# Summing seven second-half score products on VectorE, and a new order of the first outputs

**Profiler page.** How to read it: one execution, slowest core, us unless ns; L and a number is a source line. 1 busy time by engine, 2 the same in 40 slices (tenths; PEclk the granted TensorE clock), 3 DMA queues, 4 the chain that set the end, 5 groups by cost and what they waited for, 6 DMA issues and landing times.

```text
span 84.1 us, 1572 instructions; the slowest of 8 cores (83.1 to 84.1 us)
## 1 busy us (share of the span) xinstructions
PE 79.3 (94%) x570; PEld 70.9 (84%) x570; DVE 62.6 (74%) x97; ACT 43.3 (51%) x106; POOL 57.1 (68%) x64
## 2 busy tenths in 40 slices
PE   4999879999999999999999999999999999999970
PEld 4776769999999998899999998897787888888860
DVE  2054514865695799795999899787999999986780
ACT  6243299448669353299526767624340075648000
POOL 0000079999999979946989999999880389890000
PEclk9999999999999999999999999999999999999999
DMA  0969999899978987549995400000000899000085
GB/s 8 254 171 239 290 299 330 192 222 226 226 253 274 355 288 225 186 57 207 318 242 214 125 0 0 0 0 0 12 0 0 107 207 182 2 0 0 17 304 178
DMA packets 7447, 13.07 MB, mean 155 GB/s; under 512 B 912, under 2 KB 1296, under 8 KB 7440
## 3 DMA queue, kind: packets, MB, share of 16 engines
q1 hardware_dynamic: 6912, 11.93, 49.7%
q0 software_dynamic: 528, 1.05, 7.4%
HBM read 11.93 MB, written 1.05 MB: 154 GB/s over the span
## 4 chain that ended last, share of the span: by engine, by line
PE 81%; DMA 9%; SPq 2%; POOL 2%; DVE 1%; issue 1%; ACT 1%
PE ps_q L351 26%; PE ps_k L351 25%; DMA raw<-in_wk 9%; PE ps_o L412 4%; PE ps_k L447 4%; PE ps_k L451 4%; PE ps_k L448 4%; PE ps_o L447 2%; PE ps_q L448 2%; PE ps_q L447 2%; PE ps_o L451 2%; PE ps_o L448 2%; PE ps_q L451 2%; POOL wk_lo L801 2%; PE ps_s L423 1%; SPq L312 1%
## 5 line engine op out<-in xcount | busy, mean ns | idle before, releaser
L801 POOL TENSOR_TENSOR wk_lo<-raw,wk_hi 128x512 fp32r<-128x512 f32 x7 | 9.1, 1305 | 10.6 <-ACT wk_hi L516 10.6
L671 DVE SCALAR_TENSOR_TENSOR value_terms_apart<-keys,key_to_value,ps_s 128x768 f32<-128x768 f32 x12 | 12.0, 1006 | 0.1
L351 PE MATMUL ps_k<-x_hi,wk_hi 128*128 128x258 f32 (+1 forms) x64 | 10.8, 288 | 0.7 <-ACT x_hi L523 0.4
L651 DVE SCALAR_TENSOR_TENSOR score_terms_apart<-ps_q,biases,keys 128x768 f32<-128x768 f32 x8 | 8.1, 1015 | 3.8 <-PE ps_q L351 3.0
L351 PE MATMUL ps_k<-x_hi,wk_lo 128*128 128x258 f32 (+1 forms) x64 | 10.6, 285 | 0.3 <-DVE wk_lo L622 0.2
L351 PE MATMUL ps_q<-x_hi,wq_hi 128*128 128x256 f32 x64 | 10.7, 286 | 0.0
L351 PE MATMUL ps_k<-x_lo,wk_hi 128*128 128x258 f32 (+1 forms) x64 | 10.6, 284 | 0.0
L351 PE MATMUL ps_q<-x_hi,wq_lo 128*128 128x256 f32 x64 | 10.5, 284 | 0.0
L540 ACT ACTIVATE keys<-ps_k,neg_cond_key 128x257 f32<-128x257 f32 (+1 forms) x16 | 7.6, 475 | 5.5 <-PE ps_k L351 5.5
L351 PE MATMUL ps_q<-x_lo,wq_hi 128*128 128x256 f32 x64 | 10.4, 281 | 0.0
L801 POOL TENSOR_TENSOR wo_lo<-raw,wo_hi 128x512 fp32r<-128x512 f32 x8 | 10.3, 1297 | 0.1
(11 more groups left out here) (106 smaller groups left out, 168.2 us busy)
## 6 DMA issues: line engine op xcount, KB each, us to landing
raw<-in_wk SPq DMA_DIRECT2D x8, 256.0 KB, 5.9
raw<-in_wq SPq DMA_DIRECT2D x8, 256.0 KB, 5.8
raw<-in_wv SPq DMA_DIRECT2D x8, 256.0 KB, 6.7
raw<-in_wo SPq DMA_DIRECT2D x8, 256.0 KB, 4.5
x_raw<-in_xT SPq DMA_DIRECT2D x4, 264.0 KB, 5.7
raw<-in_x SPq DMA_DIRECT2D x4, 256.0 KB, 3.7
raw<-in_bo POOLq DMA_DIRECT2D x1, 1024.0 KB, 10.3
out<-raw SPq DMA_DIRECT2D x3, 256.0 KB, 2.2
```

Of the source, the lines that this page charges most:

```text
L351: mm = pe.matmul(dst, stat[a](k), mov[b](k), start=(a, b, k) == (0, 0, 0), stop=(a, b, k) == last)
L651: dve.scalar_tensor_tensor(dst, each_tap(ps_q[n % 2][:, 0:HALF]), bq[:, c:c + 1], window(c, h), ALU.add, ALU.mult).then_inc(score_term_rea ...
L671: dve.scalar_tensor_tensor(dst, window(c, h).rearrange("p j (b n) -> p b n j", b=2), key_to_value[:, c:c + 1], alpha, ALU.add, ALU.mult).t ...
L801: pool.tensor_tensor(w_lo[w][:, c, :], raw_slot(item), w_hi[w][:, c, :].bitcast(F32), ALU.subtract).then_inc(w_low_pool, 1)
```

**Old kernel.**

| what | value |
|---|---|
| median time (range of 3) | 85.86 us (85.26 to 85.89) |
| the profiled execution's own time | 85.92 us |
| its span on the slowest core | 84.1 us |
| TensorE (PE) busy | 79.3 us, 94% of the span |
| VectorE (DVE) busy | 62.6 us, 74% |
| GpSimd (POOL) busy | 57.1 us, 68% |
| ScalarE (ACT) busy | 43.3 us, 51% |
| TensorE's share of the chain that ended last | 81% |
| GpSimd's first and second sum of taps (L833, L840) | 642 ns and 807 ns on average |

**Reference program.**

```python
q = (x @ WQ_w + WQ_b).reshape(B, L, 16, 64)
k = (x @ WK_w + WK_b).reshape(B, L, 16, 64)
ak = (ax @ WK_w + WK_b).reshape(B, 1, 16, 64)
av = (ax @ WV_w + WV_b).reshape(B, 1, 16, 64)
pad_k = jnp.pad(k, ((0, 0), (1, 1), (0, 0), (0, 0)))
k_shift = jnp.stack([pad_k[:, t:L + t] for t in range(3)], axis=3)
K = jnp.concatenate([broadcast(ak), k_shift], axis=3)
V = jnp.concatenate([broadcast(av), k_shift], axis=3)
scores = jnp.einsum('blhd,blhjd->blhj', q, K) / sqrt(64)
alphas = softmax(scores)
att = jnp.einsum('blhj,blhjd->blhd', alphas, V).reshape(B, L, 1024)
return x + att @ WO_w + WO_b
```

**Modification.**

`SECOND_SUMMED` goes from 3 to 7: VectorE adds up the first seven score products of the second half, and TensorE collects two tiles of it in place of six. The first outputs of the second token tile (t = 1) go ahead of those of the first, and the collections and the spread of the second weights get new places between the outputs. The high copies of the first half's chunks 0 to 4 go to the bank of one key tile, so that later keys share the other bank. The tap sums of chunk 0 of the second half move from VectorE to GpSimd. Two condition sums on ScalarE stand ahead of the first exponential, and only the last chunk's outputs are split by columns.

```diff
--- before.py
+++ after.py
@@ -83,25 +83,25 @@
 
 LAST_COLS = (slice(0, C // 2), slice(C // 2, C))
 
-LAST_CS = (NC - 2, NC - 1)
+LAST_CS = (NC - 1,)
 
 
 SUMMED = 7
 FIRST_COLLECTS = 1 + NC - SUMMED
 
-SECOND_SUMMED = 3
+SECOND_SUMMED = 7
 SECOND_COLLECTS = 1 + NC - SECOND_SUMMED
-SECOND_SLOTS = (0, 1, 2, 3, 1, 2, 0, 3)
+SECOND_SLOTS = (0, 1, 2, 1, 2, 1, 2, 3)
 
 
 POOL_COND = [4, 5, 6, 7]
 DVE_COND = [c for c in range(NC) if c not in POOL_COND]
 
 
-DVE_SUMS = [(1, 0), (1, NC - 1)]
-
-
-FIRST_COPIES = [(0, c) for c in range(4)]
+DVE_SUMS = [(1, NC - 1)]
+
+
+FIRST_COPIES = [(0, c) for c in range(5)]
 LATER_COPIES = [(0, 5)] + [(1, c) for c in range(NC)]
 COPIES = FIRST_COPIES + LATER_COPIES
 
@@ -188,7 +188,7 @@
         high_alpha = [ps_o0[h][:, (TAPS + 2) * GT:(2 * TAPS + 2) * GT].rearrange("p (j n) -> p j n", j=TAPS)
                       for h in range(2)]
         cond_row = ps_o0[1]
-        high_copy = {hc: (ps_o0[0] if hc in FIRST_COPIES else ps_q[1][:])[:, 0:HALF] for hc in COPIES}
+        high_copy = {hc: (ps_k if hc in FIRST_COPIES else ps_q)[1][:, 0:HALF] for hc in COPIES}
 
         alpha = ps_s[:].rearrange("p (b n) -> p b n", b=2)[:, :, 0:TAPS * P].rearrange("p b (n j) -> p b n j", j=TAPS)
 
@@ -268,6 +268,10 @@
 
             return (SUMMED, SECOND_SUMMED)[h]
 
+        def key_bank(n):
+
+            return ps_k[n % 2 if n < NC + 2 else 0]
+
         def score_slot(h, c):
 
             return score_term[SECOND_SLOTS[c] if h else c % S_SLOTS]
@@ -376,9 +380,9 @@
                 if (h, c) == (1, 0):
                     before.append(((0, 1, 0), second_x_low_ready, 1))
                 if n >= 2:
-                    pe.wait_ge(k_ready, n - 1)
+                    pe.wait_ge(k_ready, n - 1 if n < NC + 3 else n)
                 cols = slice(0, XCOLS) if h == 0 else slice(1, HALF + 1)
-                dst = ps_k[n % 2][:, 0:XCOLS if h == 0 else HALF]
+                dst = key_bank(n)[:, 0:XCOLS if h == 0 else HALF]
                 mm, ended = three_passes(dst, weights("k", c), tokens(h, cols), before, ks, **order)
                 if ended:
                     mm.then_inc(k_done, 1)
@@ -437,16 +441,18 @@
 
             def output_of(h, c, t):
                 pe.wait_ge(att_hi_ready, SEQ[h, c] + 1)
-                if h == 0 and t == 0:
+                if h == 0 and t == 1:
                     pe.wait_ge(w_hi_ready, SPLIT.index(("o", c)) + 1)
                     pe.wait_ge(*low_done(("o", c)))
                     if c == 0:
-                        pe.wait_ge(att_ready, len(FIRST_COPIES))
+                        pe.wait_ge(score_term_ready, 2 * NC - 1)
+                elif h == 0 and c == 0:
+                    pe.wait_ge(score_sum_ready, SUMMED - 1 + SECOND_SUMMED - 1)
                 dst = ps_o[2 * h + t][:]
                 hi, lo = (part[h][:, c, t * P:(t + 1) * P] for part in (att_hi, att_lo))
                 pe.matmul(dst, hi, w_hi["o"][:, c, :], start=c == 0, stop=False)
                 pe.matmul(dst, hi, w_lo["o"][:, c, :], start=False, stop=False)
-                if t == 0:
+                if t != h:
                     pe.wait_ge(att_ready, SEQ[h, c] + 1)
                 mm = pe.matmul(dst, lo, w_hi["o"][:, c, :], start=False, stop=c == NC - 1)
                 if c == NC - 1:
@@ -474,33 +480,29 @@
                 if c == 0:
                     for cc in range(SUMMED - 1, NC):
                         collect_scores(0, cc)
-                if c == 6:
-                    for cc in range(SECOND_SUMMED - 1, 5):
-                        collect_scores(1, cc)
                 if c == 2:
                     spread_weights(0)
                 queries_of(1, c)
 
-            for c in range(NC - 2):
+            for c in range(4):
+                output_of(0, c, 1)
+            for c in range(4):
                 output_of(0, c, 0)
                 if c == 0:
-                    for cc in range(5, NC):
+                    for cc in range(SECOND_SUMMED - 1, NC):
                         collect_scores(1, cc)
-            pe.wait_ge(score_term_ready, 2 * NC)
-            output_of(0, 0, 1)
+            for c in range(4, NC - 2):
+                output_of(0, c, 1)
+                output_of(0, c, 0)
             spread_weights(1)
             for c in range(NC - 2, NC):
+                output_of(0, c, 1)
                 output_of(0, c, 0)
-            for c in range(1, NC - 2):
-                output_of(0, c, 1)
 
             pe.wait_ge(k_ready, 2 * NC)
-            fill = {1: NC - 2, 3: NC - 1}
-            for c in range(NC - 2):
+            for c in range(NC - 1):
                 output_of(1, c, 0)
                 output_of(1, c, 1)
-                if c in fill:
-                    output_of(0, fill[c], 1)
 
             for c in LAST_CS:
                 output_of(1, c, 0)
@@ -536,7 +538,7 @@
                     act.wait_ge(neg_cond_ready, c + 1)
                     src, dst = ps_k[n % 2][:, 1:XCOLS], keys[:, c, 1:XCOLS]
                 else:
-                    src, dst = ps_k[n % 2][:, 0:HALF], keys[:, c, XCOLS:XCOLS + HALF]
+                    src, dst = key_bank(n)[:, 0:HALF], keys[:, c, XCOLS:XCOLS + HALF]
                 act.activation(dst, src, ACT.Identity, bias=neg_cond_key[:, c:c + 1]).then_inc(k_ready, 1)
 
             def cond_sum(c):
@@ -557,7 +559,7 @@
                 if (h, c) in COPIES:
                     n = COPIES.index((h, c))
                     if n == 0:
-                        act.wait_ge(score_sum_ready, SUMMED - 1 + SECOND_SUMMED - 1)
+                        act.wait_ge(k_ready, NC + 2)
                     else:
                         act.wait_ge(att_ready, SEQ[COPIES[n - 1]] + 1)
                     if (h, c) == LATER_COPIES[0]:
@@ -589,11 +591,13 @@
             act.wait_ge(tables_in_sb, 16)
             for g in range(GROUPS):
                 act.activation(spread[:, g, :], strip_spread, ACT.Copy, scale=in_strip[:, g:g + 1]).then_inc(spread_ready, 1)
+            for cc in POOL_COND[:2]:
+                cond_sum(cc)
             exp_of(0)
             for c in range(NC):
                 keys_out(1, c)
                 if c == 0:
-                    for cc in POOL_COND:
+                    for cc in POOL_COND[2:]:
                         cond_sum(cc)
                 if c >= 3:
                     value_high(0, c - 3)
@@ -642,8 +646,9 @@
                     dve.wait_ge(group_alpha_ready, 1)
                 if h == 1:
 
-                    dve.wait_ge(scores_collected, FIRST_COLLECTS + max(c - (NC - 3), 0))
-                    dve.wait_ge(score_sum_ready, SUMMED - 1 + (SECOND_SUMMED - 1 if c > SECOND_SUMMED else 0))
+                    dve.wait_ge(scores_collected, FIRST_COLLECTS)
+
+                    dve.wait_ge(score_sum_ready, SUMMED - 1 + (0, 0, 0, 1, 2, 3, 4, 5)[c])
                 dve.wait_ge(q_done, n + 1)
                 dve.wait_ge(k_ready, n + 1)
                 if n == 0:
@@ -717,7 +722,7 @@
                                          ALU.subtract).then_inc(group_alpha_ready, 1)
 
             def add_residual(t, cols=slice(0, C)):
-                dve.wait_ge(o_done, t + 1)
+                dve.wait_ge(o_done, max(t + 1, 2))
                 dve.wait_ge(resid_ready, 16)
                 rows = raw_slot(("x", t))[:, cols]
                 return dve.tensor_tensor(rows, ps_o[t][:, cols], rows, ALU.add)
@@ -760,12 +765,15 @@
             sum_scores(1, 2)
             value_terms(0, 1)
             score_terms(1, 3)
+            sum_scores(1, 3)
             value_low(0, 0)
             value_terms(0, 2)
             value_low(0, 1)
             value_terms(0, 3)
             for c in range(4, 7):
                 score_terms(1, c)
+                if c < SECOND_SUMMED:
+                    sum_scores(1, c)
                 value_terms(0, c)
                 value_low(0, c - 2)
             score_terms(1, 7)
@@ -775,16 +783,13 @@
             softmax_weights(1)
             value_low(0, 6)
             value_low(0, 7)
-            value_terms(1, 0)
-            value_terms(1, 1)
-            own_value(1, 0)
-            value_terms(1, 2)
-            for c in range(3, NC):
-                value_low(1, c - 3)
+            for c in range(4):
                 value_terms(1, c)
-            value_low(1, NC - 3)
+            for c in range(4, NC):
+                value_low(1, c - 4)
+                value_terms(1, c)
             own_value(1, NC - 1)
-            for c in range(NC - 2, NC):
+            for c in range(NC - 4, NC):
                 value_low(1, c)
             for t in range(TILES - 1):
                 add_residual(t).then_inc(out_ready, 1)
```

**After the run.** The kernel now needs 3.3% more time.

The changed kernel takes 88.53 us (median of 6 executions, 88.30 to 93.32), the kernel before 85.81 us over the executions taken beside it: a ratio of 1.033, 95% interval 1.0295 to 1.0366. It is slower by 2.7 us.

A forecast was written before the change was run, and what follows sets the result against it. TensorE was taken to bound the kernel around the change. From 85.86 us, 1.6 us less TensorE work was outweighed by VectorE's sums and the late spread, ending the last outputs about 0.6 us later: 86.4 us, between 85.0 and 87.4.

The forecast's parts named there:

- The saving on TensorE: In the second half, four of six score collections leave TensorE's queue, freeing about 1.6 us.
- VectorE pays for the sums, partly out of idle time: VectorE gets four more score sums, 3.6 us in all, of which about 2.3 us fits into its idle time.
- The wait of 0.82 us for the key copy: VectorE's idle time behind the late key copy, 0.82 us, which the two early condition sums remove.
- The score product that gates the first output: Seventh score product on VectorE: ends near 56.7 us in place of 56.02; TensorE waits 0.5 us.
- The slow case: VectorE falls behind by all 3.6 us, the spread slips another microsecond: 87.5 us; 0.33 for slower by over 1%.
- The late spread: Spread of the second weights, behind twelve outputs and two collections, starts near 65.9 us, 2.2 us later.
- The late first output: First output on TensorE: queries done at 56.2 us, gating score product near 56.7, so TensorE waits 0.5 us.
- GpSimd's last sum of taps: End of GpSimd's value chain, with a seventh sum: ends near 78.1 us, where it ended at 75.92.
- The last outputs then end about 0.6 us later: End of TensorE's outputs: about 0.6 us later than before, although TensorE has 1.6 us less to do.
- GpSimd's pace: Value chain behind the spread: 0.64 + 0.81 us and handoffs per chunk, near 1.54 us; two outputs take TensorE 1.4 us.
- The fast case: Value chain keeps TensorE fed, only the 0.5 us wait remains: 84.8 us; 0.22 for faster by over 1%.

**Why the prediction missed.**

It forecast 86.4 us, between 85.0 and 87.4, with a chance of 0.45 for a change within 1% and 0.33 for slower by more; the kernel takes 88.53 us, against 85.81 before. The lean to the slow side was right, the size was not.

**The main cause.** The changed order puts the last score collections behind five outputs and the spread of the second half's weights behind twelve in TensorE's queue (before: behind one and seven). The second half's values therefore start 2.95 us later (63.99 to 66.94 us on one core with the same start), and only four outputs of the first half, in place of nine, are left to fill TensorE's time until they arrive. Moving only the collections behind two outputs and the spread behind eight, with all seven sums kept, brings the kernel from 88.53 to 86.84 us; giving the four extra sums back to TensorE as collections as well brings it to 86.29 us. Giving only the sums back, in the changed order, leaves it at 88.75 us: VectorE then waits 2.45 us in place of 0.63 for the collections, and the softmax starts no earlier.

**The saving on TensorE: right.** Four collections fewer were to free 1.6 us; the traces show 1.65 (1.43 ahead of the first output, 0.22 behind it).

**VectorE pays for the sums, partly out of idle time: right in kind.** Of about 3.5 us of sums, 2.1 were absorbed: its last value product ahead of the softmax starts 1.4 us later (58.48 to 59.88). The wait of 0.82 us for the key copy is gone, as forecast. The score product that gates the first output came 1.06 us later in place of 0.7, and TensorE waits 1.15 us there and not 0.5. With three sums in the same order it does not wait there at all. The slow case that was named, VectorE behind by all 3.6 us at 87.5 us, did not happen; the time went past it in another way.

**The late spread: the right mechanism, sized too small.** Twelve outputs and two collections ahead of it, in place of seven and three, were to make it 2.2 us later; it came 2.99 us later. The late first output accounts for 0.5 us of the difference: that output starts 0.3 us earlier than before where 0.8 was forecast. Another 0.2 us is the collection that went from behind the first output, which freed 0.22 us where about 0.4 was counted. GpSimd's last sum of taps, put at 2.2 us later too, came 3.3 us later, at the pace that was forecast. That the spread waits for its place is what the Trainium skill's page "TensorE: Matmul & The Clock Gate" states in Part 3, under "The mechanism": matmuls start and end in program order, with no reordering. The trace agrees: the weights were done at 65.26 us, and the spread started at 66.31, behind the outputs ahead of it.

**The step that failed: "The last outputs then end about 0.6 us later".** They ended 2.19 us later. Of the missing 1.6 us, 0.8 is the larger delay of the spread. The other 0.8 matches a wait that the forecast did not name: VectorE's own sum of the last chunk (76.62 to 77.57 us) now stands ahead of the low part of chunk 4, so the product that needs that part starts at 78.01 where it would have followed its predecessor at 77.21, and from there to the end TensorE runs without a gap. The forecast worked with GpSimd's pace and did not mention VectorE's low parts. With VectorE's old order put back, and the tap sums of chunk 0 with it, that wait is gone and the last product comes 0.75 us earlier. Which of the two did it was not tried, and the time (88.22 us) did not move by enough to be told from the changed kernel.

**A term that was missing: the end behind TensorE.** VectorE's last add started 0.39 us after TensorE's last product began before and 0.99 us after it now: 0.60 us. With both early places and three sums TensorE finishes as before (its last product 41.20 against 41.27 us behind the first spread), and the kernel is still 0.60 us slower, so this is what remains. The traces show how it comes about: the third token tile is now finished only six half-width products (0.7 us) ahead of the end in place of twelve, and three adds that begin as soon as it is finished take 1.35 us, so the last add waits for the adds ahead of it when its own product is already done. That another split would win the time back is not shown. Splitting two chunks again was tried in the changed order alone: the lag fell to 0.69 us, but late low parts held up the adds, and the time stayed at 88.54 us.

Added to the forecast, these terms give 86.4 + 0.8 + 0.8 + 0.6 = 88.6 us, against 88.53 measured. They are read from one core, so that the sum closes to 0.1 us is partly luck.

The fast case, 84.8 us, assumed that the value chain keeps TensorE fed. It did not: TensorE waited 1.15 us ahead of the first output, 0.79 ahead of the second half's outputs and 1.88 inside them, 3.8 us in all, to gain 1.65.

**What to carry to other kernels.**

When a small matmul starts a long chain on other engines (a spread of softmax weights, a collection of scores), its place in TensorE's queue can matter more than its own time: here the places alone were worth 1.7 us. Try it as early as its inputs allow, with long independent products behind it as filler and not ahead of it. Before work is moved from a full engine to a partly idle one, look at what the moved work gates: here 1.65 us left TensorE, and the change brought it 3.8 us of waits. Count a change of order to the very end of the kernel, with the order on each engine that feeds the last products and with the adds and stores behind the last matmul.
